# A fused attention and expert kernel: another order of TensorE's work in the turns of the first attention

**Profile.** How to read it: one execution, slowest core, us unless ns; L and a number is a source line. 1 busy time by engine, 2 the same in 40 slices (tenths; PEclk the granted TensorE clock), 3 DMA queues, 4 the chain that set the end, 5 groups by cost and what they waited for, 6 DMA issues and landing times. The chain is left out here.

```text
span 352.1 us, 4509 instructions; the slowest of 8 cores (340.6 to 352.1 us)
## 1 busy us (share of the span) xinstructions
PE 317.7 (90%) x1451; PEld 132.0 (37%) x1451; DVE 238.7 (68%) x536; ACT 240.0 (68%) x308; POOL 128.4 (36%) x124
## 2 busy tenths in 40 slices
PE   6696599996999999998899999999997999799696
PEld 2352022321232232231122333323443997454285
DVE  3874758764476666778867878893678377775833
ACT  2650989994799999989999998894776004404510
POOL 0143556664445665433443434332443011001400
PEclk9885589999699999999999999999999899989979
DMA  6575778853000010010000000000000000000000
GB/s 128 144 164 147 179 197 289 226 135 85 26 32 21 10 32 31 0 32 30 1 32 30 26 5 31 27 6 0 0 2 0 0 3 0 0 2 1 0 2 30
DMA packets 17785, 18.50 MB, mean 53 GB/s; under 512 B 2401, under 2 KB 14178, under 8 KB 17762
## 3 DMA queue, kind: packets, MB, share of 16 engines
q1 hardware_dynamic: 17762, 18.21, 19.1%
HBM read 13.23 MB, written 4.98 MB: 52 GB/s over the span
## 5 line engine op out<-in xcount | busy, mean ns | idle before, releaser
L680 POOL TENSOR_TENSOR r_m<-r_m,r_l 128x512 f32<-128x512 f32 x64 | 81.6, 1276 | 106.0 <-ACT r_l L820 106.0
L820 ACT ACTIVATE r_l<-r_l 128x1536 f32<-128x1536 f32 (+2 forms) x65 | 94.5, 1456 | 0.0
L843 DVE COPY r_m<-ps_second 128x512 f32<-128x512 f32 x64 | 44.3, 691 | 44.5 <-PE ps_second L707 40.2
L739 PE MATMUL ps_g<-r_m,kv 128*64 128x512 f32 x256 | 70.7, 631 | 0.0
L739 PE MATMUL ps_g<-r_l,kv 128*64 128x512 f32 x256 | 70.6, 630 | 0.0
L805 ACT ACTIVATE r_l<-ps_l 128x1024 f32<-128x1024 f32 x64 | 64.6, 1009 | 2.0 <-PE ps_l L707 2.0
L811 ACT ACTIVATE r_l<-r_l 128x512 f32<-128x512 f32 x64 | 40.3, 629 | 25.1 <-DVE r_l L851 24.9
L882 DVE TENSOR_TENSOR r_m<-r_l,ps_first 128x512 f32<-128x512 f32 x64 | 43.7, 683 | 5.9 <-ACT r_l L820 5.8
L851 DVE TENSOR_TENSOR r_l<-r_m,ps_first 128x512 f32<-128x512 f32 x64 | 44.0, 687 | 2.2
L707 PE MATMUL ps_first<-qk_st 64*128 64x512 bf16 x64 | 25.5, 399 | 13.0 <-DVE r_m L882 5.5
L1215 POOL TENSOR_TENSOR b_r<-b_r 128x512 f32<-128x512 f32 x15 | 15.8, 1051 | 52.1 <-ACT b_r L1203 52.1
(11 more groups left out here) (167 smaller groups left out, 328.7 us busy)
## 6 DMA issues: line engine op xcount, KB each, us to landing
rq_rep<-rq_scr SPq DMA_DIRECT2D x16, 256.0 KB, 3.1
qk_st<-qk_scr SPq DMA_DIRECT2D x3, 512.0 KB, 8.2
qk_scr<-parts SPq DMA_DIRECT2D x2, 672.0 KB, 4.4
qk_st<-qk_scr SPq DMA_DIRECT2D x1, 1024.0 KB, 7.8
qk_st<-qk_scr SPq DMA_DIRECT2D x6, 128.0 KB, 2.5
qk_st<-qk_scr SPq DMA_DIRECT2D x3, 256.0 KB, 3.9
qk_scr<-parts SPq DMA_DIRECT2D x2, 384.0 KB, 9.6
qk_scr<-parts SPq DMA_DIRECT2D x3, 224.0 KB, 5.7
```

Source lines behind the costliest of these rows:

```text
L680: nc.gpsimd.tensor_tensor(r, r, product[:, k % L_SLOTS, :], ALU.mult).then_inc(first_inverted, 1)
L739: last = nc.tensor.matmul(ps_g[a * KV:(a + 1) * KV, n % 2, :], kv[:, hp, a, j, :], r[:, a, :], start=j == 0, stop=j == SEQ_TILES - 1)
L820: nc.scalar.activation(r, r, ACT.Exp, scale=-1.0).then_inc(inverted, 1)
L843: nc.vector.tensor_copy(r_m[:, k % M_SLOTS, 0, :], ps_second[:]).then_inc(second_copied, 1)
```

**Timings so far.**

- time, median of 3 runs: 348.89 us (347.29 to 349.61)
- span of the profiled execution, slowest core: 352.1 us
- spans of the 8 cores: 340.6 to 352.1 us
- TensorE matmuls busy, whole span: 317.7 us, 90%
- ScalarE busy: 240.0 us, 68%
- VectorE busy: 238.7 us, 68%
- GpSimd busy: 128.4 us, 36%
- 100 to 140 us: TensorE, ScalarE, VectorE busy: 40.00, 37.88, 27.61 us
- 180 to 220 us: TensorE, ScalarE, VectorE busy: 39.35, 36.61, 31.14 us
- granted TensorE clock, 100 to 260 us: 1.00

**Computes.**

```python
# x: (4, 1024, 128) f32, 16 heads of 8; two layers follow with experts, attention b, experts
q, k = elu(q) + 1, elu(k) + 1
attn_num   = einsum('bhid,bhjd->bhij', rope(q), rope(k))
attn_denom = einsum('bhid,bhjd->bhij', q, k)
out = einsum('bhij,bhjd->bhid', attn_num / attn_denom, v)     # no softmax: a quotient of two scores
x = x + out.transpose(0, 2, 1, 3).reshape(B, N, D) @ w_out + b_out
x = x + ffn(layernorm(x)); x = x + attn_b(layernorm(x)); x = x + ffn(layernorm(x))
```

**Modification.** In each turn TensorE takes the two groups of r x kv products together (`use_m`, `use_l`), and behind them the scores of the l tile and of the m tile together, where before the l scores stood between the two groups of products. The output projection of the pairs 0 to 6 of the first half, one tile of 128 tokens in each of four turns, becomes two tiles in every other turn (turns 3 and 1 of a round). The projections of the second half already take two tiles in a turn, in twelve of its turns, and keep their places. No work is added or left out, and every wait stands with the operation that it stood with.

```diff
-PROJECT_AT = {divmod((n + 1) * ROUND_TURNS + PROJECT_TURN + t, ROUND_TURNS): (n, [t])
-              for n in range(PAIRS - 1) for t in range(BT)}
+PROJECT_AT = {divmod((n + 1) * ROUND_TURNS + PROJECT_TURN + 2 * half, ROUND_TURNS): (n, range(BT)[of_half(half)])
+              for n in range(PAIRS - 1) for half in range(2)}
 PROJECT_AT[PAIRS, PROJECT_TURN] = (PAIRS - 1, range(BT))
@@
                 if k >= LAG:
                     use_m(k - LAG)
+                    use_l(k - LAG)
                 if -1 <= k < len(TURNS) - 1:
                     l_score(k + 1)
-                if k >= LAG:
-                    use_l(k - LAG)
                 if k + M_BANKS < len(TURNS):
                     m_score(k + M_BANKS)
```

**Estimate beforehand.** The prediction took a loop through TensorE, ScalarE and VectorE, 6.50 us per two turns, to bound the turns with two-tile projections. Its sum was 348.9 + 4.8 - 0.6 + 0.5, about 353.5 us; it predicted 353.0, range 347.0 to 357.5.

**Effect.** New time over old: 1.0132, so slower.

| | before | after |
|---|---|---|
| time, median of four executions (us) | 348.48 (347.29 to 349.61) | 354.85 (354.03 to 355.45, and one of 382.42) |
| ratio after to before | | 1.0132, 95% interval 1.008 to 1.0184 |
| spans of the 8 cores in the profiled execution | 340.6 to 352.1 | 348.5 to 353.7 |
| median core's span, from these | 343.2 | 352.2 |

The account below looks back on a forecast made before the run.

Parts of the forecast that it names:

- That TensorE set the pace before: Kernel before, first half: a one-tile turn repeats after 3.08 us with no wait of TensorE in it.
- What the change saves on TensorE: Per turn: products together some 0.15 us, scores together 0.1, fewer projections 0.1; TensorE then needs about 2.75 us.
- The loop of 6.50 us: Two-tile projection turns: m score through both product groups, l scores, ScalarE and VectorE to m score two turns later; 3.25 a turn.
- one chain of turns carries all the projections: First half: projections recur every second turn, so always the same chain of turns holds them.
- The 28 turns with projections of the first half, +4.8 us: First half: 28 turns go from 3.08 to 3.25 us each, as the loop sets the pace; +4.8 us.
- The twelve two-tile turns of the second half, -0.6 us: Second half: twelve turns where TensorE took 3.30 us and the loop gives 3.25; -0.6 us.
- The turns without a projection, +0.5 us: Their loop of 5.86 us per two turns is near ScalarE's own need; later l scores cost perhaps +0.5 us in all.
- The forecast's rival: Loop doesn't bind; 28 turns win 0.15 us each, twelve 0.35; 341 us. Chance of faster by over 1%: 0.14.

**Why the prediction was right, and what it missed.**

The kernel took 354.85 us, 6.4 more than before (1.3% by the ratio), against a forecast of 353.0 (347.0 to 357.5). The forecast's own sum came to 353.5, and no reason was given for the half microsecond less. Below, "turns 9 to 36" means from the start of ScalarE's logs of the l tile in turn 9 to that in turn 36, as the median of the eight cores' traces.

**The main cause of the outcome.** The l scores moved behind both groups of r x kv products. That put a second group of products into a loop that closes every two turns: m scores (0.32 us until the next start), two-tile projection (0.64), products of the m and of the l inverses (0.91 and 0.96), l scores until ScalarE can start (0.43), its logs (0.92) and its exponential (1.47), VectorE's product and the release of the m scores two turns on (0.87). The timeline after the change has these starts, 6.52 us in all, 3.26 us a turn, against 3.08 before. With the l scores alone put ahead of the products the kernel took 342.8 us, and turns 9 to 36 fell from 87.4 to 80.1 us.

**That TensorE set the pace before: right.** A one-tile turn repeated after 3.08 us with no wait of TensorE in it, and the new projections alone, which only take work from it, brought 5.96 us per two turns, again with no wait of TensorE.

**What the change saves on TensorE: right.** The forecast was 0.15 us a turn for products together and 0.1 for scores together. The second group of products starts 0.91 us after the first instead of 1.01 and takes 0.96 until the scores, 1.87 in all, where two groups took 2.02; where the two groups of scores run back to back without a wait the second starts 0.23 us after the first (117.08 and 117.31 in the trace) instead of 0.32. These agree with the Trainium skill, "TensorEngine Tiling (Array Packing)", section "Key Properties": a change of the tiling mode drains TensorE. The number type changes at the same places (f32 products, bf16 scores), and no run separates the two. TensorE's busy time fell from 312.7 to 301.9 us, the medians of the eight cores. None of it came back as time, for TensorE then waited instead: for the m scores' release it waited 0.90 us in every second turn.

**The loop of 6.50 us: right**, measured 6.52. The claim that one chain of turns carries all the projections was tested by spreading them over both parities: 3.10 us a turn instead of 3.26. With one-tile projections in each turn in the new order the loop took 6.30 us, the 0.42 us of one tile in place of 0.64.

**The 28 turns with projections of the first half, +4.8 us: right.** Turns 8 to 36, which hold them all, took 91.1 us instead of 86.2, +4.9. Turns 9 to 36 leave out the first of them, +4.0.

**The twelve two-tile turns of the second half, -0.6 us: wrong in its sign**, measured +0.6 (38.75 to 39.33 us between turns 49 and 61). The step that failed is the 3.30 us taken for all of them before. Before, nine of these twelve turns took 3.30, but the other three 3.00, 3.22 and 2.79, so that the average was 3.23; after, it was 3.28, where the forecast had 3.25. With the new order of products and scores alone they also took 39.3, with the new projections alone 38.8: the loss belongs to the order.

**The turns without a projection, +0.5 us: of the right kind**, measured +0.9 between turns 36 and 49. The forecast put their loop near ScalarE's own need of about 2.9 us a turn; ScalarE's turns without a wait took 2.80.

**The start of the stage: missed.** The forecast left the first turns out. There TensorE runs at the granted clock of 0.50, a group of products takes up to 1.97 us instead of 1.08, and on core 6 the l scores behind two of them kept ScalarE waiting 2.08 us. The first three turns went from 8.2 to 9.6 us, in the changed kernel as with the new order of products and scores alone, and took 7.8 with the l scores first. This 1.3 us (8.25 to 9.56) was in no term of the sum.

Together the sum had +4.7 us, and the median core's turns grew by 6.7. The range was wide enough for the wrong sign and the missing start; the near hit of the total doesn't bear out these two terms.

**The forecast's rival, 341 us if the l scores came early enough and ScalarE set the pace at about 2.9 us a turn: not this kernel, but near what is possible.** With the l scores ahead of the products the kernel took 342.8 us, two turns 5.88 or 5.74 us. Not for the reason given, though: ScalarE alone needs 2.80 us a turn, and on the best core TensorE waited 0.19 us in 24 turns of 69.7 us. The same grouping of products and projections wins 1.2 to 3% against the kernel before once the l scores stand first.

**What stays open.** The time is that of the slowest core, the sums by turn are of the median one. Over the executions that the ratios compare, the median core's span was 342.4 us before and 349.8 after (+7.4, and +6.7 in the traced turns), 346.3 with the new order alone, 340.8 with the new projections alone, 337.0 with the l scores first and 346.0 with the projections spread over both parities. These follow the sums by turn. How much of such a difference the slowest core keeps isn't settled: with the new order alone the time grew by 0.28% only (interval -0.13 to +0.7%).

**What to carry to other kernels.**

When an engine's work is regrouped to save its own time, write down for each thing it hands on how long the consumer's answer takes to come back to it, and add up the loop with the new order: the start of the work behind is what moves, and here the sum of a loop over two turns, 6.52 us, set the pace although TensorE's own work had become less. Put the work that others wait for ahead of the bulk whose results are needed later (here 0.3 us of scores ahead of 1.9 us of products: 354.9 to 342.8 us). And where two chains of turns alternate, spread the optional work over both; all of it in one chain cost 0.16 us a turn.

**What the runs showed of the hardware that was not expected.**

One late transfer can cost a core about as much as the whole change in question. In the traced execution of the kernel before, core 3 took 352.1 us and the next slowest 345.4. Its timeline:

```profile
85.76 0.69 DVE L861 TENSOR_TENSOR gq<-ps_g,rq_rep 128x512 f32<-128x512 f32 x1 [4.70 <-DMA rq_rep<-rq_scr]
...
88.47 0.58 PE L707 MATMUL ps_first<-qk_st 64*128 64x512 bf16 x1 [3.63 <-issue]
...
89.73 1.98 PE L739 MATMUL ps_g<-r_m,kv 128*64 128x512 f32 x4
```

and its windows (the granted clock is third from the end):

```profile
81.00:84.00 3.00, 3.00 (x16) 0.88 (x14) 0.06 (x1) 2.41 (x3) 1.78 (x3) 1.00 0.52 153
84.00:88.00 4.00, 0.84 (x4) 0.00 (x0) 2.21 (x4) 0.20 (x1) 1.33 (x2) 0.87 0.19 55
88.00:92.00 4.00, 3.53 (x10) 1.03 (x10) 2.43 (x4) 3.24 (x4) 1.20 (x1) 0.50 0.16 57
92.00:96.00 4.00, 4.00 (x16) 0.98 (x14) 1.56 (x3) 2.54 (x3) 1.89 (x4) 0.77 0.00 0
```

VectorE waited 4.70 us for the rotated queries, TensorE ran dry behind it (0.84 of 4 us busy), and then the granted clock fell to 0.50, so that the next products took 1.98 us. Turns 9 to 36 took 89.3 us on this core and 83.2 on the undisturbed ones, 6.1 us for a wait of 4.7. After the change one core waited 3.04 us in that way and lost 91.0 - 87.4 = 3.6 us. The wait is for the same transfer in every trace and ends between 78 and 87 us, and it is more frequent where the turns run faster: two of the eight cores after the change, four before, seven with the l scores first (0.76 to 3.44 us), where turns 9 to 36 took 80.1 us on the median core and 78.6 on the one without it. Why the transfer comes late on some cores isn't shown. Comparing the same stretch on undisturbed cores shows differences of a microsecond that the slowest core's time covers up.
